# Gated cross-attention with a routed FFN on one core: gates fetched per slot from DRAM, f16 picks and a gather ahead in the gap before the experts

**Profile.** The page is one execution under the profiler, slowest core; times in us unless marked ns, Lnnn a source line. Parts: engine busy times, 40 slices in busy tenths (PEclk is TensorE's granted clock), DMA queues, the critical chain, the costliest instruction groups (busy, mean ns, idle before and its releaser), DMA issues.

```text
span 307.7 us, 7978 instructions
## 1 busy us (share of the span) xinstructions
PE 280.5 (91%) x2810; PEld 243.7 (79%) x2810; DVE 229.2 (74%) x534; ACT 187.6 (61%) x447; POOL 130.9 (43%) x152
## 2 busy tenths in 40 slices
PE   6986988999999999998848899999999999999990
PEld 3665767888888988885425789999999999999980
DVE  4578576899999999876883877777776776777730
ACT  2267388889999999899201635645545556456420
POOL 3041153667767768789051023423324324233121
PEclk9998799999999999999778999999999999999997
DMA  6956134444553275810011011111111211111000
GB/s 171 322 195 221 44 113 154 156 153 156 170 170 141 66 240 175 283 34 17 3 38 47 2 36 36 38 54 28 55 46 36 60 39 46 34 39 53 15 2 0
DMA packets 20052, 28.38 MB, mean 92 GB/s; under 512 B 2717, under 2 KB 16671, under 8 KB 20016
## 3 DMA queue, kind: packets, MB, share of 16 engines
q1 hardware_dynamic: 16960, 21.97, 21.6%
q0 software_dynamic: 2240, 5.12, 5.8%
q10 hardware_dynamic: 816, 0.79, 0.8%
HBM read 23.67 MB, written 5.11 MB: 94 GB/s over the span
## 4 chain that ended last, share of the span: by engine, by line
PE 67%; DVE 17%; ACT 8%; issue 4%; DMA 1%; POOL 0%; SPq 0%; DVEq 0%; ACTq 0%
PE ps L1283 6%; PE ps L1310 6%; PE ps L1312 6%; PE ps L1284 6%; PE ps L1311 6%; PE ps L1286 6%; PE ps L1167 4%; PE ps L1139 4%; PE ps L1104 3%; PE ps L1059 3%; PE ps L1149 3%; PE ps L1133 2%; DVE row_max L805 2%; PE ps L1262 2%; DVE weights_even L797 1%
## 5 line engine op out<-in xcount | busy, mean ns | idle before, releaser
L543 POOL DMA_INDIRECT out<-weights_even,idx_out x23 | 23.3, 1015 | 92.7 <-DVE weights_even L1026 92.7
L687 ACT ACTIVATE w_qo<-ps,stage 128x128 f32<-128x128 f32 x184 | 52.3, 372 | 16.2 <-PE ps L1286 16.2
L1283 PE MATMUL ps<-xt_pair,weights_even 128*128 128x128 f16 x184 | 40.3, 219 | 1.3 <-DVE xt_pair L1002 1.2
L1284 PE MATMUL ps<-xt_pair,weights_even 128*128 128x128 f16 x184 | 40.3, 219 | 0.0
L1283 PE MATMUL ps<-xt_pair,weights_odd 128*128 128x128 f16 x184 | 40.3, 219 | 0.0
L1284 PE MATMUL ps<-xt_pair,weights_odd 128*128 128x128 f16 x184 | 40.3, 219 | 0.0
L1286 PE MATMUL ps<-xt_pair,weights_even 128*128 128x128 f16 x184 | 40.3, 219 | 0.0
L1286 PE MATMUL ps<-xt_pair,weights_odd 128*128 128x128 f16 x184 | 40.3, 219 | 0.0
L983 DVE CAST work_a<-w_qo 128x512 f16<-128x512 f32 x46 | 19.7, 427 | 24.4 <-DVE stats L991 14.8
L985 DVE TENSOR_TENSOR work_c<-w_qo,work_a 128x512 f16<-128x512 f32 x46 | 32.3, 703 | 1.6
L506 POOL TENSOR_TENSOR weights_even<-weights_odd,weights_even 128x256 f16<-128x256 f32 x32 | 22.5, 735 | 22.7 <-ACT weights_even L609 22.7
(11 more groups left out here) (188 smaller groups left out, 795.4 us busy)
## 6 DMA issues: line engine op xcount, KB each, us to landing
weights_odd<-w SPq DMA_DIRECT2D x16, 512.0 KB, 4.3
weights_even<-w SPq DMA_DIRECT2D x16, 512.0 KB, 3.9
x_rows<-x_now SPq DMA_DIRECT2D x16, 128.0 KB, 1.7
stage<-x SPq DMA_DIRECT2D x3, 512.0 KB, 9.1
stage<-x SPq DMA_DIRECT2D x2, 256.0 KB, 6.8
stage<-x_rows,idx_in POOLq DMA_INDIRECT x23, 3.0
out<-weights_even,idx_out POOLq DMA_INDIRECT x23, 2.5
work_a<-ctx ACTq DMA_DIRECT2D x1, 256.0 KB, 3.0
```

Of the source, the lines that this page charges most:

```text
L543: pool.indirect_dma_start(out, bass.IndirectOffsetOnAxis(ap=idx_out[:, a:a + 1], axis=0), y_rows[:, :], None, bounds_check=last_row, oob_i ...
L687: ins = nc.scalar.activation(h_full[:, cols], ps_h[1 - odd][:, cols], ACT.Relu, bias=b1_slots[:, f, bass.ds(a + 1, 1)])
L1283: pe.matmul(o, w_hi, x_hi[:, c, :], start=(c == 0), stop=False)
L1284: pe.matmul(o, w_hi, x_lo[:, c, :], start=False, stop=False)
```

**Starting point.**

| what | us |
|---|---|
| median of three runs | 309.12 (307.27 to 309.19) |
| the profiled execution, its own time | 309.7 |
| span of the profiled execution | 307.7 |
| TensorE busy | 280.5 (91%) |
| VectorE busy | 229.2 (74%) |
| ScalarE busy | 187.6 (61%) |
| GpSimd busy | 130.9 (43%) |
| chain that ended last | TensorE 67%, VectorE 17%, ScalarE 8% |

**Task.**

```python
x = x + tanh(g_xattn) * xattn(layernorm(x), ctx, ctx, mask, WQ, bQ, WK, bK, WV, bV, WO, bO)   # 16 heads, 64 keys
x = x + tanh(g_ffn) * ffn(layernorm(x), ...)

def ffn(x):                                       # x is 2048 x 256
    probs = softmax(x @ w_gate + b_gate)          # 8 experts
    route_p, route_idx = max(probs, -1), argmax(probs, -1)
    h = relu(x @ W1[e] + b1[e])                   # 1024 wide, for each expert e
    y = h @ W2[e] + b2[e]
    return y[route_idx, row] * route_p            # top-1
```

**Change tried.** Row numbers of a slot are computed from f16 operands whose last dimension is a pair of neighbours. The DRAM copy of the rows is laid out by partition, so that row `16 p + t` is row p of tile t; three integer operations turn these numbers back for the scatter. The probabilities are no longer multiplied through the picks on TensorE; VectorE scales them by the gate, SyncE stores them to DRAM, and GpSimd fetches them for each slot with one more indirect transfer. GpSimd also makes one gather from index 0 before the indices exist. The W2 product alternates between two PSUM banks, and its result between two row buffers. Fewer constant matmuls are issued, the load of ScalarE's Sqrt table moves behind two copies, and the normalisation of the third slot moves ahead inside its step.

```diff
+WARM_TAIL = (5, 4, 8)
...
             pool.wait_ge(x1_stored, 16)
+            pool.wait_ge(idx_zeroed, 1)
+            pool.wait_ge(xb_ready, TILES)
+            pool.wait_ge(x1_made, TILES)
+            pool.indirect_dma_start(residual[:, AHEAD, :], None, x1_dram,
+                                    bass.IndirectOffsetOnAxis(ap=idx_in[:, 0:1], axis=0)
+                                    ).then_inc(first_gathered, 16)
+            pool.wait_ge(first_gathered, 16)
             pool.wait_ge(idx_ready, 2)
...
+            def gather_gate(g):
+                wait_past(pool, gate_gathered[g % AHEAD], g // AHEAD * 16)
+                pool.indirect_dma_start(gate_p[:, g:g + 1], None, gate_dram,
+                                        bass.IndirectOffsetOnAxis(ap=idx_in[:, g:g + 1], axis=0)
+                                        ).then_inc(gate_gathered[g % AHEAD], 16)
+
             for g in range(AHEAD):
                 gather(g)
+            pool.wait_ge(prob_stored, 16)
+            for g in range(AHEAD):
+                gather_gate(g)
             for a in range(SLOTS):
                 if a + AHEAD < SLOTS:
                     gather(a + AHEAD)
+                    gather_gate(a + AHEAD)
...
@@ sync
-                sp.dma_start(x1_dram[bass.ds(t * P, P), :], x1_now[:, :]).then_inc(x1_stored, 16)
+                sp.dma_start(x1_dram.rearrange("(p t) d -> p t d", t=TILES)[:, t, :], x1_now[:, :]
+                             ).then_inc(x1_stored, 16)
...
+            sp.wait_ge(prob_ready, 1)
+            sp.dma_start(gate_dram.rearrange("(p t) n -> p (t n)", t=TILES), prob[:, :]).then_inc(prob_stored, 16)
@@ scalar
+                if i == TILES:
+                    load_sqrt()          # behind the copies of attn_t and xt_pair, ahead of split_high
...
-                if i == TILES:
-                    load_sqrt()          # was ahead of the copies
@@ vector
             for t in range(0, TILES, TPB):
                 nc.vector.tensor_tensor(
-                    pick_b[:, t:t + TPB, :],
-                    c16_sb[:, H_IOTA:H_IOTA + P].unsqueeze(1).to_broadcast([P, TPB, P]),
-                    slot_b[:, t:t + TPB].unsqueeze(2).to_broadcast([P, TPB, P]), ALU.is_equal
+                    pick_b[:, t:t + TPB, :].rearrange("p t (n i) -> p t n i", i=2),
+                    c16_sb[:, H_IOTA:H_IOTA + P].rearrange("p (n i) -> p n i", i=2).unsqueeze(1).to_broadcast(
+                        [P, TPB, P // 2, 2]),
+                    in_pairs(pair_b[:, t:t + TPB, :], TPB, P), ALU.is_equal
                 ).then_inc(picks_ready, 1)
 
             dve.wait_ge(idx_made, 1)
+            dve.wait_ge(first_gathered, 16)
...
-            nc.vector.tensor_scalar(idx_out[:, :], ps_table[:, 0:SLOTS], float(NONE), None, ALU.add
+            link(route, nc.vector.tensor_scalar(idx_all[:, :], ps_table[:, 0:SLOTS], float(NONE), None, ALU.add))
+            nc.vector.tensor_scalar(idx_low[:, :], idx_all[:, :], LOW, 7, ALU.bitwise_and, ALU.logical_shift_left
+                                    ).then_inc(idx_split, 1)
+            nc.vector.tensor_scalar(idx_all[:, :], idx_all[:, :], SHIFT, None, ALU.logical_shift_right
+                                    ).then_inc(idx_split, 1)
+            dve.wait_ge(idx_split, 2)
+            nc.vector.tensor_tensor(idx_out[:, :], idx_all[:, :], idx_low[:, :], ALU.bitwise_or
                                     ).then_inc(idx_ready, 1)
...
-            link(route, nc.vector.tensor_copy(p_parts[:, 0, :], prob[:, :]))
...
-            link(route, nc.vector.tensor_tensor(p_parts[:, 2, :], prob[:, :], p_parts[:, 1, :], ALU.subtract))
+            nc.vector.tensor_scalar(prob[:, :], prob[:, :], tanh_g[:, 1:2], 1.0 / (WSC * WSC), ALU.mult, ALU.mult
+                                    ).then_inc(prob_ready, 1)
...
-            def before3(a):              # picks times p_parts, and the table of gates: left out
...
@@ tensor
-                    keep_warm(10, c16_sb[:, :])
+                    keep_warm(WARM_TAIL[i - TILES + 1], c16_sb[:, 0:C16_WARM])
...
-            keep_warm(22, c16_sb[:, :])
+            keep_warm(16, c16_sb[:, 0:C16_WARM])
...
-            keep_warm(26, c16_sb[:, :])
+            keep_warm(11, c16_sb[:, 0:C16_WARM])
...
-                    wait_past(pe, y_ready, a)
-                    if a == 0:
-                        pe.wait_ge(gate_p_ready, 1)
-                    y = ps_y[:, 0:D]
+                    wait_past(pe, y_ready, a - 1)
+                    y = ps_y[odd][:, 0:D]
...
-            def before3(a):              # 16 matmuls of 69 columns for the table of gates: left out
```

More of the change, by code:

```diff
@@ L53 @@
 PLACE = 4 * F
+SHIFT = 4
+LOW = (TILES - 1) | NONE
 MAGIC = 12582912.0
@@ L64 @@
 C_K128 = C_EM8 + E
-C_VAL = C_K128 + TILES
-C_ECOL = C_VAL + TILES
+C_ECOL = C_K128 + TILES
 C_SLOT = C_ECOL + 1
 C_END = C_SLOT + SLOTS
+EVEN = SLOTS + 1
 H_UP = 0
@@ L72 @@
 H_IOTA = H_ONE + P
-H_END = H_IOTA + P
+H_VAL = H_IOTA + P
+H_SLOT = H_VAL + 2 * TILES
+H_END = H_SLOT + EVEN
+C16_WARM = H_VAL
 def flamingo_block(nc, x, ctx, mask_col, gates, wq, wk, wv, wo, bias_cols, b_o,
@@ L78, in flamingo_block @@
     x1_dram = nc.dram_tensor("x1_rows", (N, D), F32, kind="Internal").ap()
+    gate_dram = nc.dram_tensor("gate_rows", (N, 1), F32, kind="Internal").ap()
     with ExitStack() as stack:
@@ L142, in flamingo_block @@
         k_t = rows[:, 0:2 * D].rearrange("p (c b k) -> p c b k", c=DC, b=B)
-        y_rows = rows[:, D:2 * D]
+        y_rows = [rows[:, (n + 2) * D:(n + 3) * D] for n in range(2)]
         share = sb("share", [P, B])
@@ L176, in flamingo_block @@
         cmp_s = tail[:, 3 * P:3 * P + SLOTS * E].rearrange("p (a e) -> p a e", e=E)
-        pick_a = tail[:, 3 * P + SLOTS * E:].bitcast(F16)[:, 0:TILES * SLOTS].rearrange(
+        pick_a = tail[:, 3 * P + SLOTS * E:].bitcast(F16)[:, 0:TILES * EVEN].rearrange(
             "p (t a) -> p t a", t=TILES)
@@ L190, in flamingo_block @@
         slot_a = sb("slot_a", [P, TILES])
-        slot_b = sb("slot_b", [P, TILES])
+        pair_a = sb("pair_a", [P, TILES, 2], F16)
+        pair_b = sb("pair_b", [P, TILES, 2], F16)
         pick_b = work_b[:, :].bitcast(F16).rearrange("p (t n) -> p t n", t=TILES)
-        picked = v_blk[:, :, :, :].rearrange("p b j n -> p (b j n)").bitcast(F16)[:, 0:TILES * 4 * SLOTS].rearrange(
-            "p (t n a) -> p t n a", t=TILES, n=4)
+        picked = v_blk[:, :, :, :].rearrange("p b j n -> p (b j n)").bitcast(F16)[:, 0:TILES * EVEN].rearrange(
+            "p (t a) -> p t a", t=TILES)
         xt3 = xt_pair[:, :, :, :].rearrange("p i c t -> p (i c t)").bitcast(F16).rearrange(
             "p (n s c t) -> p n s c t", n=2, s=2, c=DC)
-        p_parts = sb("p_parts", [P, 3, TILES], F16)
-        table = sb("table", [P, 3, SLOTS])
         idx_out = sb("idx_out", [P, SLOTS], I32)
         idx_in = sb("idx_in", [P, SLOTS], I32)
+        idx_all = sb("idx_all", [P, SLOTS], I32)
+        idx_low = sb("idx_low", [P, SLOTS], I32)
         gate_p = sb("gate_p", [P, SLOTS])
@@ L209, in flamingo_block @@
         slot_16 = sb("slot_16", [BROWS, SLOTS], BF16)
-        b1_slots = tail[:, 0:FC * SLOTS].rearrange("p (f a) -> p f a", f=FC)
+        b1_slots = tail[:, 3 * P:3 * P + FC * SLOTS].rearrange("p (f a) -> p f a", f=FC)
         h_full = w_qo[:, :, :, :].rearrange("p i c d -> p (i c d)")
@@ L233, in flamingo_block @@
         ps_rank = ps_q[:, 0:(TILES + 1) * E].rearrange("p (t e) -> p t e", e=E)
-        ps_table = ps_out[:, 0:4 * SLOTS]
+        ps_table = ps_out[:, 0:SLOTS]
         ps_b1 = ps_q[:, 0:FC * SLOTS]
@@ L239, in flamingo_block @@
         ps_h = [bank(0, 2), bank(2, 2)]
-        ps_y = bank(5)
+        ps_y = [bank(6), bank(5)]
         ctx_loaded = sem("ctx_loaded")
@@ L327, in flamingo_block @@
         idx_ready = sem("idx_ready")
-        ppicks_ready = sem("ppicks_ready")
-        ptable_made = sem("ptable_made")
-        gate_p_ready = sem("gate_p_ready")
+        prob_ready = sem("prob_ready")
+        prob_stored = sem("prob_stored")
+        gate_gathered = [sem(f"gate_gathered{n}") for n in range(AHEAD)]
+        idx_zeroed = sem("idx_zeroed")
+        first_gathered = sem("first_gathered")
+        idx_split = sem("idx_split")
         gathered = [sem(f"gathered{n}") for n in range(AHEAD)]
@@ L345, in flamingo_block @@
         y_ready = sem("y_ready")
-        scattered = sem("scattered")
+        scattered = [sem(f"scattered{n}") for n in range(2)]
         warm = w_part(CHUNKS - 4, 0, 3)[:, 0:512]
@@ L451, in _ @@
             sp.wait_ge(x1_stored, 16 * TILES)
+            sp.wait_ge(prob_ready, 1)
+            sp.dma_start(gate_dram.rearrange("(p t) n -> p (t n)", t=TILES), prob[:, :]).then_inc(prob_stored, 16)
+            sp.wait_ge(prob_stored, 16)
         @block.gpsimd
@@ L526, in _ @@
             last_row = pool.to_reg(N - 1)
+            pool.wait_ge(x1_stored, 16)
+            pool.wait_ge(idx_zeroed, 1)
[5 more added lines that the diff above has]
```

(101 more changed lines are left out.)

**Predicted.** TensorE was taken to bound the slots, busy for all of 92.00 us, so the gain lay in the gap before them: 3.9 + 1.8 - 1.3, about 4.4 us, giving 304.8 us, range 302.0 to 308.6.

**Effect.** Faster: a run takes 1.1% less time than it did.

The changed kernel takes 304.76 us in the median of four runs (304.38 to 304.85), the kernel before 308.57 us beside it: a ratio of 0.9885, 95% interval 0.986 to 0.991. The profiled execution took 304.38 us, its span 302.6 us.

What follows compares the result with a forecast made beforehand.

Steps and rivals of the forecast that it cites:

- W1 of the first slot starts 3.9 us earlier: Gap before the first slot: with 11 constant matmuls and rows ready near 160.3, W1 starts near 163.5, not 167.37; 3.9 us gained.
- The rows of the first slot are ready 1.7 us earlier, since faster picks and a faster first gather outweigh the turned indices: Row chain before the first slot: normalised rows were at 162.02 and were to be ready near 160.3.
- the prediction's own terms: Row chain: picks 2.49 to about 1.3 us, smaller picks give 0.4, first gather 1.78 to about 1; indices cost 0.6, table load 0.4.
- The moved table load costs 0.4 us on ScalarE's last copies: Before the first slot: the table load delays ScalarE's last copies, about 0.4 us against the gain.
- Between W1 and the first W2, 1.8 us of work and waits for the gate table go, and the low clock takes back 1 to 1.5 us: W1's start to first W2, 8.1 us: gate table, its wait and VectorE products' waits save about 1.8; low clock loses 1 to 1.5.
- The forecast's way to slower: First two slots: fewer constant matmuls keep the clock at half, costing 11 us, about 314 us; slower by over 1% given 0.06.
- The second bank and row buffer can win little in the slots: In the slots: TensorE is busy for all of 92.00 us, so second PSUM bank and row buffer can win little.
- GpSimd's third transfer per slot has room: In the slots: GpSimd's third indirect transfer per slot has room beside its 29.95 us of busy time.

**Why the prediction was right on the time and wrong on some of its steps.**

The main cause of the gain, and its largest single part, is that TensorE issues 15 constant matmuls fewer ahead of the first slot. In the kernel before, the first slot's rows were normalised at 162.02, but TensorE worked through 26 constant matmuls until 165.8 and only then transposed them. With that one number cut from 26 to 11 in the kernel before, and nothing else changed, it took 306.01 us beside 308.18, 2.1 us less (1.2 to 2.9) of the 3.5 us that the ratio 0.9885 makes of 308.18. Put back to 26 in the changed kernel, it took 306.12 us, some 1.9 us more by the ratios, and the rows stood ready at 158.84 while TensorE took them at 162.90. By the stages of the traces either edit is worth 1.6 us: 3.1 to 3.2 us ahead of W1 (the first matmuls of the first slot), less 1.5 to 1.6 us that the lower clock takes back behind it.

The rest of the gain is what several parts leave together. Fetching the gates took away at most 2.1 us ahead of the first W2 and cost 1.96 us at the end of the kernel, so that part about breaks even. The slots won 1.12 us, and the bias product, the matmuls that pick each slot's biases ahead of the constant ones, starts 0.62 us earlier. The picks in f16, the gather ahead of the indices, the moved table load and the other constant matmuls were not undone one by one; what is said of them below is read from stages.

The prediction was 304.8 us and the measured time 304.76 us, but its gain was 4.4 us where 3.81 us were measured between the medians, and 3.5 us by the ratio. Its steps stand as follows.

- *W1 of the first slot starts 3.9 us earlier.* It does, by 3.81 us counted from the last logits matmul (22.05 to 18.24). Of these, 3.45 us are the constant matmuls between the bias product and the transposes (7.15 to 3.70 us), and 0.62 us that the bias product itself starts earlier, which waits for VectorE and so gained by the shorter picks; the transposes and copies from there to W1, at the lower clock, took 1.79 us instead of 1.53.
- *The rows of the first slot are ready 1.7 us earlier, since faster picks and a faster first gather outweigh the turned indices.* Here the prediction's own terms (1.2, 0.4 and 0.8 us won, 0.6 and 0.4 us lost) give 1.4 us, and the rows at 160.6, not at 160.3. The step was mis-sized beyond that: counted from the last logits they are ready 0.99 us earlier (16.70 to 15.71). The two smaller picks gave their 0.4 us, but a VectorE operation ahead of them took 0.67 us instead of 0.27; GpSimd was doing a cast meanwhile, and whether that is the cause is not shown. The four large picks fell from 2.49 to 1.42 us, near the 1.3 forecast. The Trainium skill's page VectorE: DVE Perf Modes, section What auto-detection actually checks, gives the mode of two 16-bit values a cycle where every tensor is 16-bit with step 1; the trace agrees, 684 ns for one pick of 512 elements before, when one operand was in f32, and 418 ns with pairs in f16. But the first gather started only 0.06 us earlier (11.02 to 10.96 us after the last logits): from the end of idx_in to the end of idx_out pass 0.60 us with the integer operations that turn the row numbers, where 0.09 passed before, and GpSimd issued 0.74 us after idx_out (154.05 to 154.79) where it took 0.29 us before (156.05 to 156.34). That step of 0.45 us was not explained by a run. The 1.78 us of the first gather fell to 1.22 us, not to 1.0, and the rows landed 0.67 us sooner (14.58 to 13.91). The rest, 0.3 us, is VectorE's: before, it came to these rows only after splitting the probabilities, which the forecast's chain of picks and gather did not have. The size did no harm, because the rows were not what W1 waited for: they were ready at 159.54, and TensorE came at 160.28.
- *The moved table load costs 0.4 us on ScalarE's last copies.* The wait is there, but it came out even. TensorE waited 0.64 us before and 1.36 us after for ScalarE ahead of the last logits, since the load now stands in front of the last weight split; yet the last tile's row sum came 0.77 us sooner (10.56 to 9.79 us after that of tile 14, on VectorE). From tile 14 to the last logits both kernels take 13.8 us.
- *Between W1 and the first W2, 1.8 us of work and waits for the gate table go, and the low clock takes back 1 to 1.5 us.* Both held. With 26 matmuls put back in the changed kernel, W1 to W2 takes 6.04 us against 8.14 before, 2.1 us; with 11 it takes 7.53 us, so the clock costs 1.49 us. Of the 2.1 us, the kernel before shows 0.68 us as the table's matmuls, 0.41 us as the wait for it, and 0.82 us as a wait for the normalised rows of a later slot:

```profile
174.66 0.44 PE L1262 MATMUL ps<-c_sb,xn 128*128 128x128 f32 x2 [0.82 <-DVE xn L1020]
```

  The last is gone by the removed products on VectorE or by the normalisation that the change moved ahead; no run parts the two. With 11, W1's first 24 matmuls run at the lower of the two clock levels, 1.2 GHz, as the profile of these stretches shows:

```profile
162.07:164.60 2.53, 2.53 (x24) 2.53 (x25) 1.84 (x8) 0.70 (x3) 1.92 (x3) 0.50 0.01 0
165.67:169.38 3.71, 3.71 (x69) 3.71 (x67) 2.91 (x7) 3.66 (x15) 1.36 (x2) 1.00 0.14 40
```

  A matmul takes 105 ns in the first line (2.53 us for 24) and 54 ns in the second. Before that TensorE had waited 3.3 us for the slot table, and the clock fell within this wait; the constant matmuls behind it ran at 0.50 too. The forecast's way to slower, a clock that stays low through two slots, did not come: the clock rose within W1 of the first.
- *The second bank and row buffer can win little in the slots.* The slots did win 1.12 us, some 0.75 us of it by the second bank and the second buffer together: with one of each put back, the stretch from the first to the last W2 grew from 123.53 to 124.28 us, with a wait of 0.58 us of TensorE ahead of the last slot's product, which the kernel before has as well. The forecast looked at the stretch in which TensorE is never idle, and left out the last slot, where no W1 stands between two products. The other 0.37 us were not isolated.
- *GpSimd's third transfer per slot has room.* In the slots it has, since no engine waited for a fetch of gates. The step failed at the end of the kernel, which the sum left out: GpSimd's last drain grew from 3.91 to 5.87 us, with 70 indirect transfers instead of 46. Without the 23 fetches of gates, which leaves the routing probability out of the result, it took 3.99 us, and the kernel 303.34 us. It is a loss of 1.96 us, more than half of the measured gain.

So the terms that the sum had came to 4.4 us as forecast (3.81 and 0.61 us), and it lacked two: 1.12 us won in the slots and 1.96 us lost behind them, which together take 0.84 us off the gain. That the time was met within 0.1 us all the same is luck: the sum was taken off 309.12 us, the median of three runs, while the kernel before took 308.57 us in four runs beside the changed one.

**What to carry to other kernels.**

Filler matmuls that keep the clock up sit in the same queue as the work that they wait for: compare when the real operand is ready with when the fillers end. Here 15 fillers too many cost 3.1 us ahead of the first expert and gave 1.5 us of clock back, so cutting them paid half of what the timeline promised. An indirect transfer that is hidden beside a bound engine can still be paid for when the kernel ends, so count what is issued and look at the last instruction of the issuing engine.

**What the runs showed of the hardware that was not expected.**

GpSimd's last drain grows with the indirect transfers of the whole kernel: 3.908, 3.990 and 5.868 us for 46, 47 and 70, about 82 ns for each. It comes after the last scatter and is counted neither as busy time nor as a wait. It does not go by bytes: the gates' rows have 4 bytes and the others 1 KB, and both kinds fit the same line. Whether it goes by transfers or by the rows in them is not shown, since every transfer here has 128 rows.

The number of constant matmuls moves when the clock rises as well as when TensorE is free. In the changed kernel, counted from the start of the bias product (156.58 and 155.84), with 11 of them the clock was still at 0.50 when W1 began 5.5 us later; with 26 it was at 1.00 when W1 began 8.6 us later. The granted clock rose 9.1 us after that start with 11 and 5.5 us with 26; in the kernel before it rose 9.2 us after that start with 11 and 5.7 us with its own 26.
